# The second layer's mixer output leaves PSUM through ScalarE and is finished by GpSimd

### Which function is being tuned?

```python
xn = _layernorm(x)
left = silu(causal_conv(xn @ W_left.T) + conv_b)
out = ssm(left, ...) * silu(xn @ W_right.T)        # 256 channels x 16 states, a scan over 1024 tokens
out = (out - mean(out)) * rsqrt(var(out) + 1e-05) * ln_g + ln_b
s = out @ W_out.T
g = silu(one_of_8_experts(xn))
x = x + s * g
```

### What was edited?

ACT reads the product from PSUM and scales it by `out_r` for each token. POOL then adds `bias_out`, multiplies by the gate `g_tok`, and, as before, adds the residual. DVE has no part in it. ACT evicts in units 13 and 15; POOL's three operations stand in units 18, 20 and 22.

```diff
-        S_SILU_Z, S_MUL, S_ADD = (13, 19), 21, (10, 22)
+        S_SILU_Z, S_BIAS, S_MUL, S_ADD = (13, 19), 18, 20, (10, 22)
...
         def dve_back(dve, B, layer, s, g, p, k):
...
-            for name in at(f, k, ("out0", "out1")) if layer == 1 else []:
-                n = int(name[3])
-                if n == 0:
-                    dve.wait_ge(back_act, 2 * s + 2)
-                    if layer_at(B[1]) is not None:
-                        dve.wait_ge(dt_ready, CH * (g + 2))
-                bank, done = take(dve, B, f"out{n}")
-                for j in range(4):
-                    m = 4 * n + j
-                    i = dve.scalar_tensor_tensor(sum_tok[:, m, :], bank[:, j * DM:(j + 1) * DM],
-                                                 out_r[:, m:m + 1], bias_out[:, :], ALU.mult, ALU.add)
-                i.then_inc(done, 1)
-            if layer == 1 and k == S_MUL:
-                taken(dve, B, "out0")
-                taken(dve, B, "out1")
-                dve.wait_ge(g_ready, g + 1)
-                dve.tensor_tensor(sum_tok[:, :, :], sum_tok[:, :, :], g_tok[p][:, :, :], ALU.mult).then_inc(back_step1, 1)
+        def pool_back(pool, B, layer, s, g, p, k):
+            if layer == 1 and k == S_BIAS:
+                taken(pool, B, "out0")
+                taken(pool, B, "out1")
+                pool.tensor_tensor(sum_tok[:, :, :], sum_tok[:, :, :], bias_out[:, :].unsqueeze(1).to_broadcast([P, TILES, DM]),
+                                   ALU.add).then_inc(back_step1, 1)
+            if layer == 1 and k == S_MUL:
+                pool.wait_ge(g_ready, g + 1)
+                pool.wait_ge(back_step1, 2 * s + 1)
+                pool.tensor_tensor(sum_tok[:, :, :], sum_tok[:, :, :], g_tok[p][:, :, :], ALU.mult).then_inc(back_step1, 1)
             if k == S_ADD[plan(B[1])]:
+                if layer == 1:
+                    pool.wait_ge(back_step1, 2 * s + 2)
...
-                else:
-                    pool.wait_ge(back_step1, s + 1)
...
         def act_back(act, B, layer, s, g, p, k):
...
+            for name in at(plan(B[1]), k, ("out0", "out1")) if layer == 1 else []:
+                n = int(name[3])
+                if n == 0:
+                    act.wait_ge(back_act, 2 * s + 2)
+                    if layer_at(B[1]) is not None:
+                        act.wait_ge(dt_ready, CH * (g + 2))
+                bank, done = take(act, B, name)
+                for j in range(4):
+                    m = 4 * n + j
+                    i = act.activation(sum_tok[:, m, :], bank[:, j * DM:(j + 1) * DM], ACT.Identity, scale=out_r[:, m:m + 1])
+                i.then_inc(done, 1)
```

More of the change, by code:

```diff
@@ L1077, in dve_back @@
                                   g_tok[p][:, tiles, :], ALU.mult).then_inc(done, 1)
-            for name in at(f, k, ("out0", "out1")) if layer == 1 else []:
-                n = int(name[3])
-                if n == 0:
-                    dve.wait_ge(back_act, 2 * s + 2)
-                    if layer_at(B[1]) is not None:
-                        dve.wait_ge(dt_ready, CH * (g + 2))
-                bank, done = take(dve, B, f"out{n}")
-                for j in range(4):
-                    m = 4 * n + j
-                    i = dve.scalar_tensor_tensor(sum_tok[:, m, :], bank[:, j * DM:(j + 1) * DM],
-                                                 out_r[:, m:m + 1], bias_out[:, :], ALU.mult, ALU.add)
-                i.then_inc(done, 1)
-            if layer == 1 and k == S_MUL:
-                taken(dve, B, "out0")
-                taken(dve, B, "out1")
-                dve.wait_ge(g_ready, g + 1)
-                dve.tensor_tensor(sum_tok[:, :, :], sum_tok[:, :, :], g_tok[p][:, :, :], ALU.mult).then_inc(back_step1, 1)
-        def pool_back(pool, B, layer, s, g, k):
+        def pool_back(pool, B, layer, s, g, p, k):
[4 more added lines that the diff above has]
+                                   ALU.add).then_inc(back_step1, 1)
+            if layer == 1 and k == S_MUL:
+                pool.wait_ge(g_ready, g + 1)
+                pool.wait_ge(back_step1, 2 * s + 1)
+                pool.tensor_tensor(sum_tok[:, :, :], sum_tok[:, :, :], g_tok[p][:, :, :], ALU.mult).then_inc(back_step1, 1)
             if k == S_ADD[plan(B[1])]:
+                if layer == 1:
+                    pool.wait_ge(back_step1, 2 * s + 2)
                 if layer == 0:
@@ L1436, in body @@
                         layer, s = local(g - 1, like - 1)
-                        pool_back(pool, (g, like), layer, s, g - 1, k)
+                        pool_back(pool, (g, like), layer, s, g - 1, (like - 1) % 2, k)
                     pool_indirect(pool, front, back, (like + 1) % 2, k)
```

### What did one profiled run look like?

The page is one execution under the profiler, slowest core; times in us unless marked ns, Lnnn a source line. Parts: engine busy times, 40 slices in busy tenths (PEclk is TensorE's granted clock), DMA queues, the critical chain, the costliest instruction groups (busy, mean ns, idle before and its releaser), DMA issues.

```text
span 2311.3 us, 34384 instructions
## 1 busy us (share of the span) xinstructions
PE 1905.5 (82%) x10872; PEld 1383.9 (60%) x10872; DVE 2047.5 (89%) x1868; ACT 1527.2 (66%) x3026; POOL 1763.6 (76%) x836
## 2 busy tenths in 40 slices
PE   6687888878787888877699897987979989898785
PEld 3454655655565655555376675765767667676664
DVE  3499999999999899998898999998999999998994
ACT  4657574765757575664758768686686876868553
POOL 0469787886969778788967968878687786877864
PEclk9898998989899898989799898998989989899797
DMA  1344444444444444444456656665666665666673
GB/s 45 123 150 148 164 158 148 161 160 155 157 165 155 156 157 155 157 149 160 168 196 231 217 202 218 218 222 191 211 214 215 222 212 194 225 211 215 209 249 100
DMA packets 193981, 414.05 MB, mean 179 GB/s; under 512 B 21312, under 2 KB 105600, under 8 KB 193792
## 3 DMA queue, kind: packets, MB, share of 16 engines
q1 hardware_dynamic: 187744, 402.46, 50.9%
q0 software_dynamic: 4096, 8.40, 1.2%
q10 hardware_dynamic: 1952, 0.87, 0.1%
HBM read 387.14 MB, written 24.51 MB: 178 GB/s over the span
## 4 chain that ended last, share of the span: by engine, by line
PE 37%; issue 20%; POOL 20%; DVE 12%; ACT 9%; DMA 1%; ACTq 0%; POOLq 0%; DVEq 0%; SPq 0%
POOL weighted L993 11%; PE y_ps L938 8%; PE side_ps L493 7%; DVE hs L986 4%; DVE b_ps L971 4%; PE b_ps L920 4%; PE side_ps L392 3%; PE side_ps L500 3%; PE side_ps L382 2%; POOL dt L1034 2%; PE side_ps L1061 1%; PE side_ps L538 1%; PE side_ps L525 1%; POOL u L1025 1%; PE side_ps L561 1%
## 5 line engine op out<-in xcount | busy, mean ns | idle before, releaser
L993 POOL TENSOR_TENSOR weighted<-hs,c_sb 128x1024 f32<-128x1024 f32 x512 | 1235.7, 2418 | 417.6 <-DVE hs L986 342.5
L986 DVE TENSOR_TENSOR_SCAN hs<-decay,b_ps 128x1024 f32<-128x1024 f32 x480 | 1095.9, 2283 | 21.1 <-DVE b_ps L971 0.5
L971 DVE TENSOR_TENSOR b_ps<-u,b_ps 128x1024 f32<-128x1024 f32 x480 | 582.1, 1213 | 94.1 <-PE b_ps L920 60.8
L938 PE MATMUL y_ps<-ident,weighted 128*128 128x128 f32 x4096 | 602.7, 296 | 18.7 <-POOL weighted L993 17.1
L938 PEld LDWEIGHTS y_ps<-ident,weighted 128*128 128x128 f32 x4096 | 532.8, 155 | 101.9 <-POOL weighted L993 29.2
L954 ACT ACTIVATE decay<-dt,A 128x1024 f32<-128x1024 f32 x480 | 548.0, 1145 | 39.0 <-DVE hs L986 36.7
L920 PE MATMUL b_ps<-parts,spread 96*128 96x512 bf16 x960 | 316.6, 414 | 132.3 <-DVE hs L986 121.6
L493 PE MATMUL side_ps<-xnT,conv_mm 128*128 128x512 f32 x512 | 238.8, 610 | 1.5 <-ACT xl L606 0.8
L920 PEld LDWEIGHTS b_ps<-parts,spread 96*128 96x128 bf16 x960 | 85.0, 103 | 227.9 <-DVE hs L986 128.2
L493 PEld LDWEIGHTS side_ps<-xnT,conv_mm 128*128 128x128 f32 x512 | 96.2, 196 | 104.2 <-issue 97.9
L392 PE MATMUL side_ps<-block_xT,expert 128*128 128x128 f32 x960 | 145.7, 301 | 13.0 <-ACT block_y L406 12.4
(11 more groups left out here) (174 smaller groups left out, 2955.5 us busy)
## 6 DMA issues: line engine op xcount, KB each, us to landing
c_sb<-bc_rows SPq DMA_DIRECT2D x512, 512.0 KB, 3.8
expert<-in_experts SPq DMA_DIRECT2D x120, 578.0 KB, 3.9
decay<-bc_rows SPq DMA_DIRECT2D x32, 512.0 KB, 4.8
block_x<-sorted_x SPq DMA_DIRECT2D x120, 64.0 KB, 3.2
sorted_y<-block_y SPq DMA_DIRECT2D x120, 64.0 KB, 2.0
x_tok<-in_x SPq DMA_DIRECT2D x8, 512.0 KB, 4.5
x_back<-in_x SPq DMA_DIRECT2D x8, 512.0 KB, 5.3
x<-x_back SPq DMA_DIRECT2D x8, 512.0 KB, 3.2
```

What stands on the lines that cost most here:

```text
L938: mm = pe.matmul(y_ps[:, cols], weighted[third(kr)][:, cols], ident[:, :], is_transpose=True, start=(layer == 1 and n == 0 and j % 4 == 0) ...
L971: dve.tensor_tensor(b_ps[k % 2][:, :], u[:, c, :], b_ps[k % 2][:, :], ALU.mult).then_inc(inject_ready, 1)
L986: dve.tensor_tensor_scan(hs[third(k)][:, :], decay[k % 4][:, :], b_ps[k % 2][:, :], 0.0, ALU.mult, ALU.add)\
L993: pool.tensor_tensor(weighted[third(k)][:, :], hs[third(k)][:, :], c_sb[k % 4][:, :], ALU.mult)\
```

### How long did it take before?

| | |
|---|---|
| median of three runs | 2313.67 us |
| the profiled execution | 2313.18 us, span 2311.3 us |
| DVE busy | 2047.5 us (89%) |
| PE busy | 1905.5 us (82%) |
| POOL busy | 1763.6 us (76%) |
| ACT busy | 1527.2 us (66%) |
| POOL L993, product with the readout row, 128x1024 | x512, mean 2418 ns |
| DVE L986, scan, 128x1024 | x480, mean 2283 ns |
| DVE L971, injection multiply, 128x1024 | x480, mean 1213 ns |
| ACT L411, 128x128 from PSUM with Relu and bias | x256, mean 366 ns |

### What happened to the run time?

The edit hardly moved the run time (+0.27%).

The changed kernel takes 2318.17 us (median of twelve runs, 2310.19 to 2322.84) against 2311.77 us for the kernel before in as many runs. The ratio is 1.0027, with a 95% interval of 1.0014 to 1.0040: a little slower. The profiled execution took 2321.41 us, with a span of 2319.6 us.

A forecast was written before the change was run, and what follows sets the result against it. The prediction took VectorE to set the pace in the second layer. From 2313.7 us it took 17 us of gain and added 3.5 us for the longer end, giving 2300 us, between 2284 and 2316 us.

The forecast's parts named there:

- the work that VectorE gave up: Per sequence, eight evictions and one multiply, 4.1 us; 29 us at most under other scans, 60% of it gained: 17 us.
- VectorE sets the pace: Second layer: VectorE's injection multiplies waited only 32.4 us in 560 us, so VectorE has little room, POOL and ACT have some.
- The bank frees sooner: Bank shared with the gate matmuls: ACT's evictions cost about as much as VectorE's, come a unit earlier and free it sooner.
- The rival: Units 18 to 23: POOL falls behind, TensorE's queue waits, VectorE loses 4 us a sequence; about 2318 us; slower given 0.19.
- POOL's room: Units 18 and 20: two more POOL operations, 4.7 us, fit some 21 us of scan waits per sequence, but not evenly.
- The end: Last sequence, nothing to hide under: two POOL operations of 2.34 us replace a 1.23 us multiply, ending 3.5 us later.

### Why was the prediction wrong?

- **Main cause.** The forecast took the work that VectorE gave up, 4.1 us for each sequence and 29 us in all, for time on the path and turned 60% of it, 17 us, into gain. That term was nil: VectorE's relief went into waiting for TensorE. Over six sequences of the second layer VectorE was busy 31.1 us less (791.5 to 760.4 us), its injection multiplies waited 39.0 us more for TensorE's injection rows (34.0 to 73.0 us), and the stretch went from 864.3 to 864.6 us; the trace of another kernel that is unchanged in this stretch shows 866.2 us. What was left of the change were its costs, and the kernel became 0.27% slower (2311.77 to 2318.17 us).
- **"VectorE sets the pace" was the step that failed.** It was read from a busy engine with few waits. VectorE does set single units: where work was taken from it, the next scan came 0.9 to 1.9 us earlier. TensorE's queue took that back within a few units. In the kernel before, between the scans of units 15 and 17, TensorE was busy 7.71 of 8.26 us and did not wait for VectorE; VectorE had waited for TensorE's rows 47 times in the six sequences already, and TensorE's row matmuls for VectorE's scans 17 times. With only the multiply by the gate moved to POOL the kernel took 2310.36 us (ratio 1.0004, 0.9989 to 1.0019): the 1.85 us gained at unit 21 were gone by scan 25. With ScalarE taking over the eviction of the second half of the tokens but not of the first, scans 13 to 17 (the scans of units 13 and 17) took 16.57 us as before: scan 16 came 0.91 us earlier, scan 17 did not.
- **The clock was not in the forecast.** Scans 21 to 25 took 20.7 us before, at a granted clock of 0.92, and 19.2 us in the changed kernel, at 1.00. That is not VectorE's relief: with VectorE's multiply still in place, in a kernel that differs from the one before only in the end of the last sequence, the one of six sequences in which the clock was 1.00 took 18.81 us there.
- The Trainium skill, "Perfetto Trace Analysis", section Identifying the Most-Contended Engine, names the engine with the highest occupancy as the one to work on first; TensorE's headroom it judges by other figures. Among the other engines this was VectorE, 791.5 of 864.3 us; this case's runs disagree, as relieving it of 31.1 us left the stretch 0.4 us longer.
- **"The bank frees sooner" was the second wrong step.** The forecast had ScalarE's evictions as cheap as VectorE's and a unit earlier. Four of them do cost about what VectorE's did (1.16 against 1.12 us), but they came 1.66 us later after the scan of unit 13, behind the silu (2.01 us), two table loads (1.28 us each), a decay and a relu in ScalarE's queue. The gate matmul (the next sequence's `xn @ W_right`), next on the same PSUM bank, waited 2.80 us in place of 1.11 us, and scans 13 to 17 took 18.50 us in place of 16.57 us. Only the eviction of the first half does this: with ScalarE on the first half alone it was 18.54 us, on the second alone 16.57 us.
- The Trainium skill, "Perfetto Trace Analysis", section Optimizing Tensor Performance, advises rotating independent matmul groups through PSUM banks, so that evicting one overlaps the next. The trace shows the price where two groups share a bank: TensorE stood 1.11 us for VectorE's eviction before and 2.80 us for ScalarE's after.
- **Moving the silu did not cure it.** With the silu queued behind the eviction, the eviction of the bank's next result stood behind the silu instead, TensorE waited 14.2 us there in six sequences, its clock fell to 0.83 to 0.91 between scans 13 and 17 in three of them, and the kernel took 2324.46 us; the same move with VectorE evicting cost nothing that can be measured (2312.68 us, ratio 1.0009, 0.9995 to 1.0023).
- **The rival had the right time by luck.** The forecast's other side, 2318 us, was to come from POOL falling behind, with VectorE waiting for rows about as long as it saved. The waiting came true (39.0 us more against 31.1 us saved), the cause did not: with POOL's addition and multiply both left out the kernel still took 2315.51 us, scans 13 to 17 took 18.51 us and scans 21 to 27 took 29.06 us, as with them. POOL's room was real.
- **The end was sized right.** It was to be 3.5 us later, with two POOL operations in place of one multiply; with the new end put into the kernel before it was 3.7 us longer (36.3 to 40.0 us from the last scan's start to the end). In the changed kernel's trace it was 5.4 us longer; the other 1.7 us are the last matmul group, 3.72 against 2.05 us, at the lower clock.
- **In the last scanned sequence** VectorE was 3.6 us less busy (112.2 to 108.6 us), and the sequence took 118.0 in place of 116.0 us. TensorE waited there 5.5 us for an expert block's input, against 1.2 us before. But the trace of the kernel before with only the new end, in which that stretch is unchanged, shows 118.0 us too, so this is not laid to the change.
- **Left open:** the shares of the loss. With the changed scanned sequences and the old end the kernel took 2317.64 us, with the old scanned sequences and the new end 2316.00 us; by the medians that is 6.4 and 4.7 us of loss, against 6.4 us for both together, and by the intervals each is worth between some 3 and 9 us.

### What carries over to other kernels?

An engine at 92% that rarely waits may be one of two that are in balance; before its work is counted as gain, look at how long the row it needs had been ready when it took it, and where it already waits for the other engine. Compare stretches at the same granted clock, since a higher one can look like the gain that was expected. An eviction that moves to another engine moves into that engine's queue: look at what stands ahead of it there, and at who needs the same PSUM bank next. Work that is hidden under another stage in most passes stands bare in the last one, and two operations of 2.34 us in place of one of 1.23 us show in full there.

### What did the runs show of the hardware that was not expected?

The last group of 16 output matmuls took 2.05 us in five of the ten traces and 3.58 to 3.78 us in the other five, after a gap of 1.3 us (1.6 us in one). In the kernel before, the granted clock of that stretch was 0.97 of full speed, near the 2.4 GHz level:

```profile
2299.50:2302.90 3.40, 2.05 (x16) 1.86 (x16) 1.23 (x5) 0.00 (x0) 0.00 (x0) 0.97 0.00 0
```

In the changed kernel it was 0.53, near the 1.2 GHz level:

```profile
2302.40:2307.40 5.00, 3.72 (x16) 3.48 (x16) 0.00 (x0) 1.18 (x5) 0.00 (x0) 0.53 0.01 2
```

It does not follow who evicts at the end: with the new end in the kernel before the group took 2.05 us, and with the old end in the changed kernel 3.74 us. In the ten traces the slow group goes with the kernels in which ScalarE evicts the second half in the scanned sequences, and the fast one with those in which VectorE does; with one trace of each kernel this is a hint, and what decides it was not tried.

The stall at the bank also goes with a higher clock later. In the four kernels in which the gate matmul waited 2.8 us for ScalarE, the granted clock between scans 21 and 25 was 1.00 in all 24 sequences, and the four units took 19.0 to 19.3 us. In the five in which it waited 1.1 us for VectorE, the clock was 0.91 to 0.92 there in 28 of 30 sequences, and the units took 19.7 to 22.0 us; in the two others it was 1.00, and they took 18.8 and 18.9 us. So the 1.7 us that TensorE stood longer at unit 14 are followed by units 21 to 24 that are some 1.5 us shorter than in the kernel before. No run changed the wait alone.
